# Last expert choice moved into the linear-attention stream, and narrower mixing products

**Profile.** How to read it: one execution, slowest core, us unless ns; L and a number is a source line. 1 busy time by engine, 2 the same in 40 slices (tenths; PEclk the granted TensorE clock), 3 DMA queues, 4 the chain that set the end, 5 groups by cost and what they waited for, 6 DMA issues and landing times. The chain is left out here.

```text
span 977.2 us, 21800 instructions
## 1 busy us (share of the span) xinstructions
PE 765.9 (78%) x7877; PEld 593.1 (61%) x7877; DVE 613.9 (63%) x1492; ACT 426.0 (44%) x897; POOL 442.7 (45%) x570
## 2 busy tenths in 40 slices
PE   1577999999999999997556776787988872776774
PEld 1144666667677777776446666754666661776663
DVE  3773567777766667674875666675566648545544
ACT  0551455555545444442633444504766642322222
POOL 0435012222246776677046666204655532667651
PEclk9975799999999999997768999958999985979897
DMA  5910000000000000000011112206000010111115
GB/s 154 295 50 0 1 2 2 2 2 1 2 2 2 14 18 13 12 13 28 1 30 42 43 41 43 20 0 195 7 19 17 18 34 8 38 42 36 38 34 173
DMA packets 35966, 36.48 MB, mean 37 GB/s; under 512 B 4515, under 2 KB 28056, under 8 KB 35876
## 3 DMA queue, kind: packets, MB, share of 16 engines
q1 hardware_dynamic: 28644, 23.19, 8.0%
q0 software_dynamic: 5120, 9.98, 4.5%
q10 hardware_dynamic: 2112, 2.10, 0.7%
HBM read 26.86 MB, written 8.91 MB: 37 GB/s over the span
## 5 line engine op out<-in xcount | busy, mean ns | idle before, releaser
L819 DVE TENSOR_REDUCE attend_negmax<-ps 128x4 f32<-128x1024 f32 (+1 forms) x128 | 139.8, 1092 | 100.5 <-PE ps L559 100.0
L742 ACT ACTIVATE attend_prob<-ps 128x1024 f32<-128x1024 f32 (+1 forms) x128 | 110.5, 864 | 164.0 <-PE ps L576 163.7
L559 PE MATMUL ps<-attend_key,attend_query 32*128 32x256 f32 (+2 forms) x1024 | 132.4, 377 | 10.9 <-DVE attend_negmax L819 9.7
L576 PE MATMUL ps<-attend_query,attend_key 32*128 32x256 f32 (+2 forms) x1024 | 129.9, 349 | 0.0
L559 PEld LDWEIGHTS ps<-attend_key,attend_query 32*128 32x128 f32 x1024 | 83.6, 193 | 54.2 <-issue 49.5
L1386 PE MATMUL ps<-sums_xT,sums_own 128*128 128x128 f32 x640 | 88.9, 289 | 34.4 <-ACT sums_hidden L1728 17.0
L1667 POOL DMA_INDIRECT sums_xs<-table,sums_source x80 | 81.8, 1022 | 74.0 <-DVE sums_source L1601 33.2
L1386 PEld LDWEIGHTS ps<-sums_xT,sums_own 128*128 128x128 f32 x640 | 83.0, 203 | 39.5 <-DVE sums_own L1375 19.8
L568 PE MATMUL ps<-attend_maxT,pick 32*128 32x256 f32 (+2 forms) x512 | 101.6, 393 | 0.5 <-ACT attend_prob L742 0.5
L576 PEld LDWEIGHTS ps<-attend_query,attend_key 32*128 32x128 f32 x1024 | 79.3, 189 | 0.4
L496 POOL TENSOR_SCALAR attend_rstd<-attend_spread 128x2 f32<-128x2 f32 x32 | 7.4, 230 | 151.7 <-DVE attend_spread L869 151.7
(11 more groups left out here) (357 smaller groups left out, 1810.6 us busy)
## 6 DMA issues: line engine op xcount, KB each, us to landing
w<-in_L_ffn_w SPq DMA_DIRECT2D x1, 4096.0 KB, 28.1
table<-rows SPq DMA_DIRECT2D x32, 128.0 KB, 1.8
x<-in_x ACTq DMA_DIRECT2D x4, 512.0 KB, 8.1
experts<-in_L_ffn_W SPq DMA_DIRECT2D x1, 2048.0 KB, 8.7
experts<-in_L_ffn_W SPq DMA_DIRECT2D x4, 512.0 KB, 9.8
rows<-outputs SPq DMA_DIRECT2D x8, 256.0 KB, 5.2
out<-expert_result SPq DMA_DIRECT2D x8, 256.0 KB, 2.5
sums_xs<-table,sums_source POOLq DMA_INDIRECT x80
```

The source lines that it names most:

```text
L559: return nc.tensor.matmul(ps[:, SCORE + i, at:at + width], query[rows, n % 3, a * 128:(a + 1) * 128], key[rows, n % 3, odd, from_:from_ + ...
L576: return nc.tensor.matmul(ps[:, KEY_SCORE + i, at:at + width], key[rows, n % 3, odd, b * 128:(b + 1) * 128], query[rows, n % 3, from_:from ...
L742: nc.scalar.activation(of_pair(t // 4, t % 4)[:, :, 0:wide], ps[:, KEY_SCORE:KEY_SCORE + 2, 0:wide], ACT.Exp).then_inc(prob_ready, 1)
L819: last = nc.vector.tensor_reduce(out=negmax[:, s // 4 % 2, :, r:r + 2, odd].rearrange("p a r -> p r a"), in_=ps[:, SCORE:SCORE + 2, 0:2 * ...
```

**Starting point.**

- median of 3 runs (lowest to highest): 972.01 us (970.59 to 976.72)
- the profiled execution's own time: 978.95 us
- its span in the trace: 977.2 us, mean granted clock 0.894
- busy over the span: PE 765.9 us, VectorE 613.9, ScalarE 426.0, GpSimd 442.7

**Task.**

```python
# t: 4096 tokens x 128 channels; x: (16, 128, 16, 16)
x = x + L0_spatial_gate(group_norm(x))
x = L1_attention(x)                              # softmax over 256 positions, 8 heads
t = to_tokens(x)
t = t + L2_window_attention(ln(t))
t = t + L2_ffn(ln(t))     # 16 experts, top 2: mean over an expert's tokens of silu(x @ w1[e].T),
                          # y_mean = h_mean @ w2[e].T, out = sum_k softmax(top2)[k] * y_mean[idx_k]
t = t + L3_attn(ln(t))    # causal linear attention, 8 heads of 16, q, k = relu(.) + 0.001
t = t + L3_ffn(ln(t))
x = from_tokens(t)

def L3_ffn(x, Ws, bs, W1, b1, W2, b2):           # 8 experts, F = 512
    logits = xt @ Ws + bs
    probs = softmax(logits); prob_max = max(probs); routes = argmax(probs)
    y_e = gelu(xt @ W1[e] + b1[e], exact) @ W2[e] + b2[e]
    return y_{routes} * prob_max
```

**Patch.**

- `attend_linear` chooses the experts for groups of four tiles of tokens (eight groups) on VectorE, counts them by small BF16 matmuls, and gives each token a row in a DRAM tensor `slots`, in which each expert has a region of its own. GpSimd scatters the rows there by 32 indirect DMAs, one in each slot from `s = 17` on; the loop runs to slot 48 (before: 43). Each row carries its token's number in a 129th column. SyncE fills the rows behind the end of each region with blanks. The table is no longer written.
- `expert_outputs` has no ordering left. SyncE loads each tile by a plain DMA from a row whose number it loads into a register; the token numbers for the storing scatter are copied out of the loaded tile by VectorE.
- `mix_means` multiplies over 32 rows and 256 columns, in four row groups, in place of 128 rows and 512 columns; VectorE adds four pieces of 1,024 elements for eight of 512, and makes two masked copies instead of eight.

```diff
+REGION = TOKENS + 128
+BLANK_ROW = E3 * REGION
...
                 load_experts(sp)
-                for n in range(IMAGES):
-                    sp.wait_ge(rows_ready, n + 1)
-                    sp.dma_start(table[1 + N * n:1 + N * (n + 1), :].rearrange("(a p) c -> p a c", p=128),
-                                 rows[:, 2 * n:2 * n + 2, :]).then_inc(table_written, 16)
-                sp.wait_ge(table_written, 16 * IMAGES)
+                sp.wait_ge(blank_set, 2)
+                sp.dma_start(slots[BLANK_ROW:BLANK_ROW + 128, :], blank[:]).then_inc(filled, 16)
+                sp.wait_ge(fills_known, 1)
+                for e in range(E3):
+                    at = sp.value_load(fill_row[0:1, e:e + 1], min_val=0, max_val=BLANK_ROW)
+                    sp.dma_start(slots[bass.ds(at, 128), :], blank[:]).then_inc(filled, 16)
+                sp.wait_ge(filled, 16 * (E3 + 1))
+                sp.wait_ge(scattered, 16 * TILES)
             @block.gpsimd
             def _(pool):
@@ -998,7 +1038,20 @@
...
+                nc.gpsimd.memset(blank[:, 0:C], 0.0).then_inc(blank_set, 1)
+                nc.gpsimd.memset(blank[:, C:C + 1], 1.0).then_inc(blank_set, 1)
+                nc.gpsimd.tensor_copy(before16[:], consts["before"][:])
+                nc.gpsimd.tensor_copy(ones16[:], consts["ones"][:]).then_inc(counts_cast, 1)
                 signals.clear(pool)
+                def scatter(t):
+                    pool.wait_ge(position_ready, t // TOGETHER + 1)
+                    if t == 0:
+                        pool.wait_ge(numbered, 1)
+                    pool.wait_ge(rows_ready, t // 2 + 1)
+                    nc.gpsimd.indirect_dma_start(
+                        out=slots[:, :], out_offset=bass.IndirectOffsetOnAxis(ap=position[:, t:t + 1], axis=0),
+                        in_=rows[:, t, :], in_offset=None, bounds_check=BLANK_ROW - 1).then_inc(scattered, 16)
...
+                    if 0 <= s - 17 < TILES:
+                        scatter(s - 17)
...
+                def count(g):
+                    pe.wait_ge(chosen_ready, g + 1)
+                    if g == 0:
+                        pe.wait_ge(counts_cast, 1)
+                    pe.wait_ge(vaug_ready, min(2 * g + 9, IMAGES))
+                    pe.wait_ge(tokens_ready, min(2 * g + 6, IMAGES))
+                    own = chosen[:, g % 2]
+                    wide = TOGETHER * E3
+                    nc.tensor.matmul(ps[:, MISC, 0:wide], before16[:], own.rearrange("p t e -> p (t e)"), start=True,
+                                     stop=False, skip_group_check=True)
+                    for k in range(1, TOGETHER):
+                        nc.tensor.matmul(ps[:, MISC, k * E3:wide], ones16[:],
+                                         own[:, 0:TOGETHER - k].rearrange("p t e -> p (t e)"), start=False,
+                                         stop=False, skip_group_check=True)
+                    for k in range(TOGETHER):
+                        mm = nc.tensor.matmul(ps[:, MISC, wide:wide + E3], ones16[:], own[:, k], start=False,
+                                              stop=k == TOGETHER - 1, skip_group_check=True)
+                    mm.then_inc(counted, 1)
...
+                        if s % 4 == 0 and 0 <= s // 4 - 4 < GROUPS:
+                            count(s // 4 - 4)
...
+                def choose(g, rest):
+                    tiles = slice(TOGETHER * g, TOGETHER * (g + 1))
+                    index = consts["index"][:, None, 0:E3].to_broadcast(few)
+                    own = logits[:, tiles, :]
+                    if not rest:
+                        dve.wait_ge(logits_taken, 2 * g + 2)
+                        link(nc.vector.tensor_tensor(own, own, gate_bias[:, None, :].to_broadcast(few), ALU.add))
+                        link(nc.vector.tensor_reduce(out=top[:, tiles], in_=own, axis=AX.X, op=ALU.max))
+                        link(nc.vector.tensor_tensor(scratch[:], own, top[:, tiles, None].to_broadcast(few),
+                                                     ALU.is_equal))
+                        return
+                    link(nc.vector.tensor_tensor(scratch[:], scratch[:], index, ALU.mult))
+                    link(nc.vector.tensor_reduce(out=first[:], in_=scratch[:], axis=AX.X, op=ALU.min))
+                    nc.vector.tensor_tensor(chosen[:, g % 2], index, first[:, :, None].to_broadcast(few),
+                                            ALU.is_equal).then_inc(chosen_ready, 1)
+                def place_tokens(g):
+                    wide = TOGETHER * E3
+                    dve.wait_ge(counted, g + 1)
+                    nc.vector.tensor_tensor(base[:, g + 1, :], base[:, g, :], ps[:, MISC, wide:wide + E3], ALU.add)
+                    nc.vector.tensor_tensor(risen[:], ps[:, MISC, 0:wide].rearrange("p (t e) -> p t e", e=E3),
+                                            base[:, g, None, :].to_broadcast(few), ALU.add).then_inc(counts_read, 1)
+                    dve.wait_ge(counts_read, g + 1)
+                    link(nc.vector.tensor_tensor(risen[:], risen[:], chosen[:, g % 2], ALU.mult))
+                    link(nc.vector.tensor_reduce(out=place[:], in_=risen[:], axis=AX.X, op=ALU.add))
+                    nc.vector.tensor_copy(position[:, TOGETHER * g:TOGETHER * (g + 1)], place[:])\
+                        .then_inc(position_ready, 1)
+                def list_tiles():
+                    total, padded, end, jump = (ends[:, i, :] for i in range(4))
+                    final = base[:, GROUPS, :]
+                    nc.vector.tensor_copy(fill_row[:], final).then_inc(fills_known, 1)
+                    link(nc.vector.tensor_tensor(total, final, base[:, 0, :], ALU.subtract))
+                    link(nc.vector.tensor_scalar(ends_int[:], total, 127.0, None, ALU.add))
+                    link(nc.vector.tensor_single_scalar(ends_int[:], ends_int[:], 7, ALU.arith_shift_right))
+                    link(nc.vector.tensor_copy(padded, ends_int[:]))
+                    link(nc.vector.tensor_tensor_scan(end, consts["ones"][:, 0:E3], padded, 0.0, ALU.mult, ALU.add))
+                    link(nc.vector.tensor_scalar(jump, padded, -128.0, float(REGION), ALU.mult, ALU.add))
+                    shape = [128, S3, E3]
+                    link(nc.vector.tensor_tensor(past[:], end[:, None, :].to_broadcast(shape),
+                                                 consts["tile"][:, 0:S3, None].to_broadcast(shape), ALU.is_le))
+                    link(nc.vector.tensor_tensor(jumps[:], past[:], jump[:, None, :].to_broadcast(shape), ALU.mult))
+                    expert_at, jumped, row_at = (tile_at[:, i, :] for i in range(3))
+                    link(nc.vector.tensor_reduce(out=expert_at, in_=past[:], axis=AX.X, op=ALU.add))
+                    link(nc.vector.tensor_reduce(out=jumped, in_=jumps[:], axis=AX.X, op=ALU.add))
+                    link(nc.vector.scalar_tensor_tensor(out=row_at, in0=consts["tile"][:, 0:S3], scalar=128.0,
+                                                        in1=jumped, op0=ALU.mult, op1=ALU.add))
+                    link(nc.vector.tensor_scalar(tile_expert[:], expert_at, float(E3 - 1), None, ALU.min))
+                    link(nc.vector.tensor_scalar(tile_row[:], row_at, float(BLANK_ROW), None, ALU.min))
+                nc.vector.tensor_copy(rows[:, :, C:C + 1].bitcast(UINT32), consts["token"][:, :, None])\
+                    .then_inc(numbered, 1)
+                link(nc.vector.tensor_scalar(base[:, 0, :], consts["tile"][:, 0:E3], float(REGION), None, ALU.mult))
...
+                    g = s // 4 - 4
+                    if s % 4 == 1 and 0 <= g < GROUPS:
+                        place_tokens(g)
+                    if s % 4 in (2, 3) and 0 <= g + 1 < GROUPS:
+                        choose(g + 1, s % 4 == 3)
...
+                list_tiles()
...
                 pe.wait_ge(spread_ready, 1)
-                flat = spread[:].rearrange("p j c -> p (j c)")
                 for g in range(PARTS):
-                    for a in range(2):
-                        i = 2 * g + a
-                        if i >= 4:
-                            pe.wait_ge(added, i - 3)
-                        nc.tensor.matmul(ps[:, 2 + i % 4, :], weightT[:, g, :], flat[:, a * 512:(a + 1) * 512],
-                                         start=True, stop=True).then_inc(mixed, 1)
+                    for r in range(4):
+                        part = slice(32 * r, 32 * r + 32)
+                        if g >= 2:
+                            pe.wait_ge(added, g - 1)
+                        mm = nc.tensor.matmul(ps[:, 4 * (g % 2) + r, 0:2 * C], weightT[part, g, :],
+                                              spread[part].rearrange("p j c -> p (j c)"), start=True, stop=True)
...
-                for j in range(PER):
+                for j in range(2):
                     last = nc.vector.tensor_scalar(spread[:, j, :], meansT[:], consts["part"][:, j:j + 1], None,
```

(113 more changed lines are left out.)

32 lines of the change are left out of this document (21 added, 11 removed).

**Outcome.** The kernel now needs 4.5% less time.

| | before | after |
|---|---|---|
| median of 10 runs each (lowest to highest) | 974.46 us (968.63 to 978.51) | 930.82 us (926.68 to 934.02) |
| ratio, 95% interval | | 0.9554 (0.9524 to 0.9583) |
| span of the profiled execution | 977.2 us | 927.8 us |
| mean granted clock | 0.894 | 0.905 |

The account below looks back on a forecast made before the run. It took VectorE's adds to bound the mixing, GpSimd's scatters the linear attention's end, and 2.6 us a tile the expert loop (VectorE about 2.5). Sum: 972 - 6 + 6 + 2 - 22 = 952 us, stated as 949, range 930 to 968.

Parts of the forecast that it names:

- The mixing gains 6 us: Mixing of the means: with 32-row products VectorE's adds bound it, about 5.5 us instead of 11, six masked copies fewer; 6 us off.
- Scatters and choosing cost 6 us while the linear attention still computes scores: Linear attention, 15 slots with scores: scatters almost fill GpSimd, VectorE gets some 0.6 us a slot; 6 us added in all.
- The ordering stage goes, and a tail of scatters comes in its place; 2 us are lost: After the last mask: ordering of about 18 us vanishes, GpSimd tail sets the end, first transpose at about 833 us; 2 us lost.
- The expert loop falls to 2.6 us a tile; 22 us gained: Last experts' loop: without gathers, 2.6 us a tile instead of 3.15; 22 us off.
- the sum for VectorE: Expert loop, VectorE per tile: 0.77 + 0.69 us, 0.29 for y, 0.1 token, some 0.6 register; about 2.5 us.
- The total: Whole kernel: 949 us, range 930 to 968; faster by over 1% given 0.82.
- The way to slower: Scatters delay masks by 1.42 us each (21 us), VectorE's chains add 9, loop only 3.1 us a tile: 996 us; slower 0.07.

**Why the prediction was right, and where it was off.**

The main cause of the result is that GpSimd no longer issues the gathers in the loop of the last experts. Before, GpSimd issued one gather and one store for each of the 40 tiles, 1.08 + 1.12 us and a gap of 0.3 us behind each, 2.8 us a tile, and the loop, counted from its first product to the last output y, took 126.1 us. Now it issues the store alone, TensorE works without a gap at 1.895 us a tile, and the loop takes 78.1 us. That is shown in four steps: with the gathers back on GpSimd the loop took 122.9 us; with the same gathers into tiles that nobody reads, 124.4 us; with two tiny GpSimd instructions a tile and no DMA in their place, GpSimd's last store came 119.1 us after the first product (127.7 before, 79.7 after) and the kernel took 972.31 us beside 975.7 us of the kernel before; with the same traffic on SyncE the loop stayed at 78.2 us.

GpSimd's time alone thus gives back 39.4 of the 48.0 us by which the last store moved. Some 3.5 us of that are due to the stand-ins, with which GpSimd took 2.89 us a tile where the gathers made 2.80 (an estimate from these two numbers, over 39 turns). What made up the remaining 9 to 12 us wasn't isolated. Two more matmuls a tile on TensorE, in the kernel with the gathers back, added 16.6 us to its busy time and 3.0 us to the loop (125.9 us), so TensorE's work is not it. TensorE's granted clock, 0.90 in the loop before and 0.97 after, is not needed for most of the gain, since the loop with the gathers back took 122.9 us at 0.96; it may have a part in the rest, and no run changed it alone.

- **The mixing gains 6 us.** Right: 5.8 us between the two traces, 5.6 with the mixing alone put back. The wait of VectorE for the products fell from 5.5 to 1.6 us, its additions from 5.5 to 4.7 us, and six of eight masked copies went, 1.2 us.
- **Scatters and choosing cost 6 us while the linear attention still computes scores.** Right in kind, a little high: from the first mask to the last 117.9 us became 122.3, 4.4 us more, and 0.6 us came at the start. The 14 scatters in that stretch took GpSimd 17.9 us with their gaps, and its idle time ahead of its masks fell from 38.6 to 27.1 us: it took most of them in.
- **The ordering stage goes, and a tail of scatters comes in its place; 2 us are lost.** 3.0 us were lost between the last mask and the first product, but the agreement is luck. The forecast had the last mask end at 799 us, which is its end before (793.15 us) and the 6 us for the scatters ahead of it, and set 833 us for a transpose against 830.84 us before; these 2 us hold the 6 us already, and the sum added both. By its own terms the tail took 34 us (25 for 17.5 scatters, 3 for square roots, 2 for landing, 4 for the stage change and first load) where it had taken 37.7 us, a gain of 3.7 us. (The transpose at 830.84 us is the third; the first came at 827.83.) Measured from the end of the last mask, the scatters were issued after 27.7 us, as reckoned, but the third transpose came after 40.7 us. The step that was missing is SyncE's eight fills of blank rows, to which no time was given: they held the stage until 824.6 us, 8 us after the last scatter. With half of them on ScalarE the stretch from last mask to first product fell by 3.4 us. GpSimd's scatters may still be behind it, since the fills came 2.95 and 3.56 us apart beside them and 1.09 us apart after them.
- **The expert loop falls to 2.6 us a tile; 22 us gained.** This is the term that was mis-sized, by more than a factor of two: 1.95 us a tile, 48.0 us gained. The step that failed is the sum for VectorE, 0.77 + 0.69 + 0.29 + 0.1 + 0.6 = 2.5 us. The four operations have the lengths reckoned (0.763 + 0.680 + 0.282 + 0.148 = 1.87 us), but they overlap at their ends, so VectorE was busy for 63.0 us over 40 tiles, 1.58 us a tile. And of the 0.6 us for loading the weights' address into a register only 0.27 us showed as idle time in front of each copy. Together that is about 1.85 us a tile. The 0.6 us had been read from moments of the kernel before at which VectorE stood idle, with 0.57 us between y and the copy; even there the average was less, 15.1 us in front of 38 copies, 0.40 us each. That left TensorE as the bound, at 1.895 us a tile and not 2.1, with VectorE just below it.
- **The total.** 949 us was forecast and 930.82 measured. It lies inside the range of 930 to 968 by 0.8 us, where single runs spread from 926.68 to 934.02: that it fell inside is luck. Of the 43.6 us gained by the medians, 23 had been forecast; the missing ones are the loop's. The direction and the place of the gain were right for the reason given, GpSimd's issue time.
- **The way to slower.** Every scatter delaying a mask by its full 1.42 us would have cost 21 us; it cost 4.4 with VectorE's chains included.

The Trainium skill, "DMA: Bandwidth & Descriptors", section "SWDGE vs HWDGE vs iDMA", says that descriptors of DMAs issued on GpSimd are generated by GpSimd itself, those of SyncE and ScalarE by hardware. The traces agree as far as they go: a gather or a store occupies GpSimd for 1.03 to 1.13 us on average, and 40 more plain loads on SyncE cost the loop nothing.

**What to carry to other kernels.**

Add up what one engine issues per turn of a loop, DMAs on GpSimd with their gaps included; it bounds the loop even where nobody waits for what it fetches. A cost read from the chain of waits at a moment when the engine is idle (a register load, the start of a queue) must not be added in full to the busy time of a loop that keeps the engine fed: here 0.27 of 0.6 us was left. Nor should the lengths of an engine's instructions be added up where they overlap at their ends (1.58 us busy for a sum of 1.87). When work moves out of a serial stage into a stream, list everything that must follow the last piece, here the fills too, since the stage ends with the slowest of them. And a difference taken between two absolute times holds every earlier change: it must not be added to them again.

**What the hardware showed.**

- A wide GpSimd instruction stretches VectorE's copy between SBUF tiles: with a mask of 128 x 1280 elements per tile (1.34 us) the copy of 128 x 1156 took 2,188 ns instead of 763; beside 128 x 2 powers it took 810. The Trainium skill, "SBUF — State Buffer", section "SBUF: two separate sides", has VectorE and GpSimd share an exclusive lock on one pair of ports, held for a whole instruction. The wide mask fits this: 763 + 1,337 = 2,100 ns. The small powers do not fit it plainly: GpSimd spent 1.6 of every 2.9 us on them, and the copy grew by 0.05 us. VectorE's additions out of PSUM did not slow down (676 ns beside the mask, 680 without).
- The blank fills, plain DMAs of SyncE at a register's address, came slowly while GpSimd issued scatters. The first gaps were 2.95 and 3.56 us, with scatters running until 816.5 us; from 818.32 us on they were 1.09 us each. With half the fills on ScalarE, SyncE's gaps were 4.98 and 3.57 us and then, behind the last scatter, 1.06 us. What they wait for there stays open. The loads of rows in the last experts' loop did not suffer from the stores that GpSimd issued beside them: with 40 more loads it still took 78.2 us.
